# Layer 1 attention: inverse on two lanes first, attention in the third lane's turns

**Trace summary.** The page is one execution under the profiler, slowest core; times in us unless marked ns, Lnnn a source line. Parts: engine busy times, 40 slices in busy tenths (PEclk is TensorE's granted clock), DMA queues, the critical chain, the costliest instruction groups (busy, mean ns, idle before and its releaser), DMA issues.

```text
span 476.4 us, 7864 instructions
## 1 busy us (share of the span) xinstructions
PE 425.3 (89%) x2811; PEld 264.6 (56%) x2811; DVE 294.0 (62%) x666; ACT 233.5 (49%) x446; POOL 111.4 (23%) x137
## 2 busy tenths in 40 slices
PE   7979989999888988988798887999999998888896
PEld 5666222233232573374454455999799876752544
DVE  2989988786933454846778641665367445754572
ACT  1410767675777635726666444453553355432340
POOL 7201111111110110001543220664257233311000
PEclk9979999999999999999899788999999999888999
DMA  6381268300011000372165002000000000000000
GB/s 180 125 197 67 53 140 176 67 2 1 3 29 35 0 1 1 115 191 56 56 172 136 5 20 60 0 1 1 1 2 1 1 1 0 1 1 0 1 22 23
DMA packets 29339, 23.19 MB, mean 49 GB/s; under 512 B 14590, under 2 KB 26262, under 8 KB 29302
## 3 DMA queue, kind: packets, MB, share of 16 engines
q1 hardware_dynamic: 29302, 22.70, 18.6%
HBM read 17.23 MB, written 5.24 MB: 47 GB/s over the span
## 4 chain that ended last, share of the span: by engine, by line
PE 58%; DVE 14%; SPq 9%; DMA 6%; ACT 6%; issue 5%; POOL 0%; DVEq 0%; ACTq 0%; POOLq 0%
PE ps L964 8%; PE ps L972 8%; PE ps L534 5%; SPq L347 4%; PE ps L504 3%; PE ps L524 3%; SPq L303 3%; DMA KS<-parts_layer 3%; PE ps L670 2%; PE ps L952 2%; DVE negm L1089 2%; PE ps L846 2%; PE ps L899 2%; PE ps L935 2%; PE ps L687 1%
## 5 line engine op out<-in xcount | busy, mean ns | idle before, releaser
L1657 ACT ACTIVATE PT<-ps 128x512 f32<-128x512 f32 x128 | 69.1, 602 | 51.2 <-PE ps L524 51.0
L1089 DVE TENSOR_REDUCE negm<-ps 128x1 f32<-128x512 f32 x128 | 81.1, 681 | 17.1 <-PE ps L504 16.8
L1920 POOL TENSOR_TENSOR late<-late 128x544 f32<-128x544 f32 (+1 forms) x36 | 41.8, 1162 | 72.4 <-ACT late L1782 72.3
L964 PE MATMUL ps<-late 128*128 128x136 f32 x384 | 54.0, 285 | 0.9 <-DVE late L1489 0.8
L504 PE MATMUL ps<-KS,QS 72*128 72x512 bf16 x128 | 50.6, 395 | 4.6 <-DMA KS<-parts_layer 3.7
L964 PEld LDWEIGHTS ps<-late 128*128 128x128 f32 x384 | 49.5, 194 | 3.8 <-DVE late L1489 3.4
L1782 ACT ACTIVATE late<-ps 128x544 f32<-128x544 f32 x48 | 29.9, 624 | 43.9 <-PE ps L964 43.9
L524 PE MATMUL ps<-QS,KS 75*128 75x512 bf16 x128 | 47.1, 382 | 3.9 <-DMA QS<-negT 2.2
L1478 DVE SCALAR_TENSOR_TENSOR late<-ps,late 128x544 f32<-128x544 f32 (+1 forms) x36 | 22.8, 636 | 34.7 <-ACT late L1782 34.5
L972 PE MATMUL ps<-late 128*128 128x136 f32 (+1 forms) x288 | 40.7, 283 | 2.6 <-DVE late L1478 2.6
L972 PEld LDWEIGHTS ps<-late 128*128 128x128 f32 x288 | 38.1, 196 | 6.1 <-DVE late L1478 4.7
(11 more groups left out here) (249 smaller groups left out, 743.2 us busy)
## 6 DMA issues: line engine op xcount, KB each, us to landing
QS<-parts_layer SPq DMA_DIRECT2D x24, 120.0 KB
KS<-parts_layer SPq DMA_DIRECT2D x24, 120.0 KB
QS<-parts_layer SPq DMA_DIRECT2D x24, 96.0 KB
KS<-parts_layer SPq DMA_DIRECT2D x24, 96.0 KB
parts_layer<-early SPq DMA_DIRECT2D x16, 128.0 KB, 3.6
parts_layer<-QS SPq DMA_DIRECT2D x8, 160.0 KB, 1.8
parts_layer<-early SPq DMA_DIRECT2D x8, 160.0 KB, 1.9
xT<-in_xT SPq DMA_DIRECT2D x2, 256.0 KB, 3.0
```

What stands on the lines that cost most here:

```text
L964: r = mm(head_ps(l, j, 0, WA), Wl[l][:, j, 0:P], Wl[l][:, j, :], start=True, stop=True)
L1089: v.tensor_reduce(negm[:, g % 2, u:u + 1], bank(m % 3), AX.X, ALU.max, negate=True).then_inc(S["smax_done"], 1)
L1657: f(PT[:, k % 2 * 4 + n % GH, :], bank(3 + n % 3), ACT.Exp, scale=MAPS).then_inc(S["exp_done"], 1)
L1920: g_.tensor_tensor(Fl[l][:, :, at:WA], Wl[l][:, :, at:WA], W2l[l][:, :, at:WA], ALU.subtract).then_inc(S["f_ready"], 1)
```

**Starting point.**

| what | before |
|---|---|
| median of 3 runs | 476.39 us (474.88 to 478.92) |
| profiled execution, its own time | 478.41 us |
| its span | 476.4 us |
| mean granted TensorE clock | 0.96 |
| busy: TensorE matmul / VectorE / ScalarE / GpSimd | 425.3 / 294.0 / 233.5 / 111.4 us |

**Task.**

```python
kernel_1 = softmax(einsum('bhld,bhmd->bhlm', Q, K_lm))      # tokens x landmarks
kernel_2 = softmax(einsum('bhmd,bhnd->bhmn', Q_lm, K_lm))   # landmarks x landmarks
kernel_3 = softmax(einsum('bhmd,bhld->bhml', Q_lm, K))      # landmarks x tokens
K = kernel_2
V = K.swapaxes(-1, -2) / jnp.max(jnp.sum(K, axis=-2))       # one maximum over all heads and sequences
for _ in range(6):
    KV = K @ V
    V = 0.25 * V @ (13 * I - KV @ (15 * I - KV @ (7 * I - KV)))
X = (kernel_1 @ V) @ (kernel_3 @ values)
```

**Change tried.** The inverse begins with two lanes at ticks 0 and 2, which take the groups 0, 2, 5 and 1, 3, 6; the third lane takes groups 4 and 7 from tick 43. The scale is known before: the landmark scores of the second sequence (groups 4 to 7) are no longer taken from the bf16 stacks that come back by DMA but from fp32 data in SBUF, with queries masked for each head. Of the attention, groups 0 and 1 and the maxima of groups 2 and 3 stay ahead of the inverse; the rest of groups 2 to 7 goes to fixed ticks up to 44. The landmark exponents are written straight into the inverse's array, and column sums are read from PSUM without a copy. PSUM banks and buffers are assigned anew, and the scores of kernel_1 and the mixes move to later ticks. The diff, cut to its core:

```diff
+LANE_GROUPS = ((0, 2, 5), (1, 3, 6), (4, 7))
+LANE_FROM = (0, 2, 43)
-K1_TICKS = {t: n for n, t in enumerate((9, 11, 13, 15, 17, 19, 21, 23, 41, 42, 43, 44, 47, 48, 49, 50, 52, 54, 56, 58,
-                                        80, 81, 82, 83, 89, 91, 93, 95, 97, 99, 101, 103))}
-MIX_TICKS = {38: 0, 40: 1, 46: 2, 77: 3, 79: 4, 86: 5, 116: 6}
+MAX_BANKS = ((0, 1), (1, 3), (5, 6), (5, 6))
+MAX_TICKS = {t: tuple(range(32 + (t - 10) * 4 // 3, 32 + (t - 9) * 4 // 3)) for t in range(10, 34)}
+ROW_TICKS = {16: 4, 22: 5, 28: 6, 34: 7}
+SCORE_TICKS = {t: n for n, t in enumerate((*range(2, 10), *range(20, 24), *range(26, 30), *range(32, 36), *range(38, 42)), GH * AHEAD)}
+VALUE_TICKS = {7: 2, 11: 3, 25: 4, 31: 5, 37: 6, 42: 7}
+TURN_Y_TICKS = {9: 2, 13: 3, 27: 4, 33: 5, 39: 6, 44: 7}
+K1_TICKS = {t: n for n, t in enumerate((*range(43, 51), *range(56, 68), *range(83, 95)))}
+MIX_TICKS = {52: 0, 54: 1, 77: 2, 79: 3, 81: 4, 116: 5, 118: 6}
...
             def landmark_scores(g):
...
+                    q, k = (QL(0, h0 + j, PROD), KL(0, h0 + j, PROD)) if b == 0 else (masked[g - NG][:, j, :], qk1[3][:, T:LW])
+                    r = mm(ps[:, bk, tile(j)], q, k, start=True, stop=True)
...
+            def mask_queries(k):
+                v.tensor_tensor(masked[k], qk1[2][:, T:LW].rearrange("p (o m) -> p o m", o=1).to_broadcast([P, GH, LM]),
+                                headmask[:, GH * k:GH * k + GH].rearrange("p (h o) -> p h o", o=1).to_broadcast([P, GH, LM]),
+                                ALU.mult).then_inc(S["mask_ready"], 1)
...
             for tick in range(LAST_TICK):
...
+                for n in MAX_TICKS.get(tick, ()):
+                    maxima(n // (2 * GH), n % (2 * GH))
+                if tick in ROW_TICKS:
+                    free_bank7(tick)
+                    turn_maxima(ROW_TICKS[tick])
+                if tick in SCORE_TICKS:
+                    value_scores(SCORE_TICKS[tick] // GH, SCORE_TICKS[tick] % GH)
+                if tick in VALUE_TICKS:
+                    free_bank7(tick)
+                    landmark_values(VALUE_TICKS[tick])
+                if tick in TURN_Y_TICKS:
+                    free_bank7(tick)
+                    turn_values(TURN_Y_TICKS[tick])
```

More of the change, by code:

```diff
@@ L86 @@
 LANES = 3
+LANE_GROUPS = ((0, 2, 5), (1, 3, 6), (4, 7))
+LANE_FROM = (0, 2, 43)
+LANE = {g: lane for lane, groups in enumerate(LANE_GROUPS) for g in groups}
 STEPS = 1 + 2 * ITERS
@@ L93, in lane_step @@
     for lane in range(LANES):
-        n, rest = divmod(tick - 2 * lane, LANES)
-        if tick < 2 * lane or rest:
+        n, rest = divmod(tick - LANE_FROM[lane], LANES)
+        if n < 0 or rest:
             continue
-        g = n // STEPS * LANES + lane
-        return (g, n % STEPS) if g < G else None
+        return (LANE_GROUPS[lane][n // STEPS], n % STEPS) if n < len(LANE_GROUPS[lane]) * STEPS else None
     return None
@@ L191, in build @@
         bvb = sb("bvb", [P, P])
-        sums = sb("sums", [P, GH])
-        rsum = sb("rsum", [P, GH])
+        neg2, sums, rsum = (cw[:, 0, n, :].rearrange("p (g h) -> p g h", g=G) for n in range(3))
+        headmask = sb("headmask", [P, H])
         cmax = sb("cmax", [P, 3])
@@ L218, in build @@
         vd = view(early, 0, E0 * PD)
-        vu = view(early, 1024, C0, P)
-        hc = view(early, 2048, HC, T)
+        vu = view(early, 1088, C0, P)
+        hc = view(early, 2112, HC, T)
         act_sb = view(early, 2048, 2, T)
         gu_sb = view(early, 3072, 2, T)
-        w1 = view(early, 4096, HC, P)
-        w2 = view(early, 4608, B, HC, P)
+        w1 = view(early, 4160, HC, P)
+        w2 = view(early, 4672, B, HC, P)
         room = QS[:, 1, :].bitcast(F32)
@@ L229, in build @@
             k, words = n % 2, PARTS * LW // 2
[L230 to L233, removed]
+            buf, at = ((room, 0), (early, 4352))[n // 2]
+            parts1.append(buf[:, at + k * words:at + (k + 1) * words].bitcast(BF16).rearrange("p (i t) -> p i t", i=PARTS))
+            qk1.append(room[:, 2 * words + k * LW:2 * words + (k + 1) * LW] if n < 2 else view(late, 4096 + k * LW, LW))
+            res1.append(room[:, 2 * words + (2 + k) * LW:2 * words + (3 + k) * LW] if n < 2 else view(late, 1632 + k * LW, LW))
         AY = view(early, 0, B * H, WA)
@@ L260, in build @@
         Fl = [lane_tile(late, 8 * GW), lane_tile(late, 9 * GW), lane_tile(rows0[:].rearrange("p b k f -> p (b k f)"), 0)]
-        colsum = view(late, 0, 2, T)
+        k1_home = [PT[:, 0:4, :], PT[:, 4:8, :], view(room0, 2048, GH, T)]
         cos, sin, rot = PT[:, 0, :], PT[:, 1, :], PT[:, 2:4, :]
-        ek2 = featT[:, 0, :].rearrange("p (h m) -> p h m", h=GH)
+        masked = [buf.rearrange("p (h m) -> p h m", h=GH) for buf in (y0T[:, 0, :], y0T[:, 1, :], outT[:], featT[:, 0, :])]
         ysb = featT[:, 1, 0:P]
-        neg2 = sb("neg2", [P, GH])
         x3 = x
@@ L714, in maxima @@
                 h = g % NG * GH + u // 2
[L715 to L718, removed]
+                bk = MAX_BANKS[g // 2][n % 2]
+                if u == 0:
+                    pe.wait_ge(S["heads_in"][g % NG], landmark_stacks(b, g % NG))
+                if n >= 2:
+                    pe.wait_ge(S["m_done"], n - 1)
+                if g == AHEAD and u == 0:
+                    pe.wait_ge(S["l1k_ready"], B)
+                if g == NG and u == 0:
+                    pe.wait_ge(S["k2_exp"], GH * G)
                 if u % 2 == 0:
[L720 removed]
+                    r = mm(bank(bk), QL(b, h, PROD), KS1[b][0:PROD, h, 0:T], start=True, stop=True)
                 else:
                     for t in range(NT):
[L723 removed]
+                        r = mm(ps[:, bk, tile(t)], QS1[b][0:PROD, h, tile(t)], KL(b, h, PROD),
                                start=True, stop=True)
@@ L754, in landmark_values, with column_sums, free_bank7 @@
                 pe.wait_ge(S["k3_exp"], GH * (g + 1))
-                for kb in blocks:
+                for kb in range(NT):
                     for j in range(GH):
-                        r = mm(ps[32 * j:32 * j + VW, 4, 0:P], V[:, b, kb, h0 + j, :],
+                        r = mm(ps[32 * j:32 * j + VW, bk, 0:P], V[:, b, kb, h0 + j, :],
                                PT[:, g % 2 * 4 + j, tile(kb)], start=(kb == 0), stop=(kb == NT - 1))
[L759 to L768, removed]
+                r.then_inc(S["yv_ps"], 1)
+            def column_sums(*groups):
+                for g in groups:
+                    pe.wait_ge(S["m_done"], 2 * GH * AHEAD)
+                    pe.wait_ge(S["a_ready"], g + 1)
+                    if g == NG:
+                        pe.wait_ge(S["col_done"], 1)
+                    k = g % NG * 32
+                    mm(ps[k:k + 32, 0, :], ones[:, 0:32], AY[:, GH * g:GH * g + GH, 0:P], start=True, stop=True
+                       ).then_inc(S["col_ps"], 1)
             def turn_values(g):
                 pe.wait_ge(S["yv_sb"], g + 1)
-                pe.wait_ge(S["col_copy"], g + 1)
-                pe.wait_ge(S["n_copy"], min(g + 3, G))
-                nc.tensor.transpose(ps[:, 5, 0:P], ysb[:], ident[:]).then_inc(S["ytr_ps"], 1)
+                if g == 0:
+                    pe.wait_ge(S["n_copy"], AHEAD)
+                elif g == 1:
+                    pe.wait_ge(S["n_copy"], NG)
+                nc.tensor.transpose(ps[:, 7, 0:P], ysb[:], ident[:]).then_inc(S["ytr_ps"], 1)
+            def free_bank7(tick):
+                pe.wait_ge(S["n_copy"], NG + before(ROW_TICKS, tick))
+                pe.wait_ge(S["yv_sb"], AHEAD + before(VALUE_TICKS, tick))
+                pe.wait_ge(S["y_ready"], AHEAD + before(TURN_Y_TICKS, tick))
             up0(0, 0)
@@ L838, in _ @@
             maxima(1, 5)
+            landmark_scores(3)
             maxima(1, 6)
@@ L842, in _ @@
             turn_maxima(1)
-            def squares(g):
+            column_sums(0)
+            value_scores(0, 0)
+            column_sums(1, 2)
+            value_scores(0, 1)
+            column_sums(3)
+            landmark_scores(4)
+            value_scores(0, 2)
+            landmark_scores(5)
+            maxima(2, 0)
+            value_scores(0, 3)
+            landmark_scores(6)
+            maxima(2, 1)
+            maxima(2, 2)
+            landmark_values(0)
+            landmark_scores(7)
@@ new lines, in _ @@
+            for u in range(3, 2 * GH):
+                maxima(2, u)
+            turn_values(0)
+            turn_maxima(2)
+            value_scores(1, 0)
+            maxima(3, 0)
+            column_sums(4)
+            value_scores(1, 1)
+            maxima(3, 1)
+            column_sums(5)
+            value_scores(1, 2)
+            maxima(3, 2)
+            column_sums(6)
+            value_scores(1, 3)
+            maxima(3, 3)
+            column_sums(7)
+            maxima(3, 4)
+            landmark_values(1)
@@ new lines, in squares @@
+            def squares(g):
+                pe.wait_ge(S["y_ready"], g + 1)
+                if g < 2:
```

(161 more changed lines are left out.)

179 lines of the change are left out of this document (98 added, 81 removed).

**Forecast.** TensorE was taken to bound the kernel from layer 1's attention on, VectorE becoming the new limit. The sum 21 - 2.8 - 4 - 3 - 1 gave about 10 us won: 466 us, range 453 to 479.

**Effect.** Change in run time: +4.0%.

The changed kernel takes 495.76 us (median of 4 runs, 494.9 to 500.11); the kernel before takes 477.65 us in the runs beside it. The ratio is 1.0397, with a 95% interval of 1.0345 to 1.0449: the change makes the kernel slower by 4%. The profiled execution took 496.4 us. Times are medians of all executions; a ratio is taken over the executions that no slow state disturbed, against the kernel before in the same session, so it need not equal the quotient of two medians.

A forecast was written before the change was run, and what follows sets the result against it.

The forecast's parts named there:

- Of the 21 us I let 1 us remain elsewhere: Layer 1's attention and the inverse's two-lane end: of about 21 us TensorE loss, only 1 us stays outside the priced terms.
- the thin end: Between 400 and 420 us, only two inverse lanes still run: 3.0 us idle, 1.8 us lost to the clock.
- 4 of stall on VectorE: Ticks 10 to 33: 4 us of stall, with 37 us of VectorE work against an estimated 33 us on TensorE.
- VectorE in the ticks: Ticks 10 to 33: VectorE is the new limit, 37 us of maxima, lane steps, small copies and divisions.
- Rows that come late: Score products of the late attention groups: 3 us lost to rows that arrive late.
- The strongest way to a slower kernel: Six late groups each hold the lanes for rows: 30 us, not 3, about 493 us; slower by over 1%: 0.15.
- The fp32 landmark scores: Second sequence: four sets of eight matmuls near 1.1 us replace four near 0.4 us, adding some 2.8 us.

**Why the prediction was wrong.**

**The main cause.** The change gives TensorE about the same work (201 us at full clock from the first sequence's queries to the inverse's end, before and after) and more waits in one in-order queue: 36.8 us idle there in place of 22.3, and 17.1 us lost to the lower clock in place of 11.7. With the early landmark scores of groups 1 to 3 put back in all queues the kernel took 488.06 us, 7.7 us less than the changed one; with three quarters of the late maxima's columns and the rows of the late value scores left out besides, it took 481.55 us, 6.5 us less again and 1.0032 (0.999 to 1.0074) of the kernel before. Those two steps take back as much as the change lost. The second is a bound, since it leaves out work that the kernel before does too. By the profiles the second step shortened the two-lane ticks, from the inverse's first step to the first scores of kernel_1, by 12.0 us; the part behind the inverse gave 4.4 us of that back at a lower clock, and the part ahead of layer 1's queries, which no edit touches, took 3.5 us more.

**The step that failed: "Of the 21 us I let 1 us remain elsewhere".** The prediction took the idle and slow time of the old attention and of the thin end, 21 us, as a stock that the new order would use up but for 7 us of new waits in the ticks (4 of stall on VectorE, 3 of late rows) and 1 us elsewhere. In ticks 10 to 33, which it looked at, the price was near: TensorE was idle for 7.4 us there, at full clock, 1.5 us of it for late rows. But the stock was not used up. Counted from the second sequence's queries to the inverse's end, a longer stretch than the prediction's, TensorE lost 29.6 us in the kernel before (17.9 idle, 11.7 to the clock) and 40.7 us in the changed one; of these, 33.3 us lie outside ticks 10 to 33. Between the second sequence's queries and the inverse's first step it lost 8.3 us idle and 7.3 us to the clock; in the other two-lane ticks 5.2 and 6.2 us. At the end, with three lanes in place of two, it was still idle for 5.5 us between 392 and 445.6 us, most of it because the normalization of the first sequence (3.3 us) and its choice of experts (1.2 us) stood in VectorE's queue between the lane steps.

**A part of the change was not priced.** The diff also moves the landmark scores of groups 1 to 3 of the first sequence ahead. The prediction says nothing of it. That stretch became 9.4 us longer: TensorE stood 4.14 us at group 1's scores for a stack in flight, then worked at the lower clock until about 221.5 us. Putting group 1 back on its own gave 495.04 us, no gain that can be told: in the profiled execution its exponents held up the gelu behind them, and the clock fell behind another wait; one execution took 488.07 us. The whole order gave back 7.6 us in that stretch. Nor does the prediction price the new PSUM banks, two in place of three for the maxima products and one in place of two for the value scores; 6.1 us of the waits in the two-lane ticks stand at them.

**VectorE in the ticks: the time right, the limit only in part.** The prediction counted 37 us of work on VectorE for ticks 10 to 33 and called it the new limit; they took about 38 us (287.75 to 325.8 us). But VectorE was busy for only 30.7 us of them and TensorE for 30.7 us as well: they waited for each other in turn. With three quarters of the late maxima's columns left out VectorE had 11 us less to do there, and the ticks took 3.7 us less. The other ticks, up to the first scores of kernel_1, took 30 us more, and they were in no term of the sum.

**Rows that come late: the waits right, what follows them not.** Forecast 3 us; the two waits were 1.49 and 1.38 us. Behind the second the clock was low from about 334 to 345 us, some 5 us of work lost. The strongest way to a slower kernel named these rows, with the lower clock, and a time of 493 us. The time was near by luck, since most of the loss lay at other places: two of the six late groups waited, and leaving out the rows alone gave 491.73 us (ratio 1.0302, inside the noise of the changed kernel's), with 5.5 us won behind the second wait and 4.1 us lost at a lower clock in the ticks ahead.

**The fp32 landmark scores: right.** Forecast 2.8 us; four sets took near 1.0 us each in place of four near 0.2 us, some 3 us. The masks that they need cost little: making one mask in place of four shortened the part ahead of the inverse by 2.3 us, nearly all of it by a higher clock, and left the kernel at 496.83 us.

**Left open.** The kernel without the waits leaves out work on VectorE, so it bounds what they cost and is no better version. Whether this order can beat the old one with all its work was not tried, nor the changed order with the old number of PSUM banks. The part ahead of the inverse kept its loss in that kernel too (8.2 us idle, 7.4 us to the clock, in a dozen waits of at most 1.2 us), and its cause was not tested beyond the masks. How much of each wait's cost is the wait and how much the clock behind it was not separated, and the stretches are read from one profiled execution of each kernel.

**What to carry to other kernels.**

Idle time on the busiest engine is not a stock that moved work can draw on: first list what ends each wait, and see whether the new order ends it sooner. In an in-order queue, work "done early" that waits for a transfer holds up all that stands behind it. When it is moved back, its place in every engine's queue is worth a look: here one piece moved on its own gave no clear gain, and the whole order 7.7 us. Measure a cut from the point where it first acts, and not over the stretch that it lies in: over the two-lane ticks two cuts seemed to give 2.3 and 1.4 us alone and 12.0 us together, but from where they act they gave 3.7 and 5.5 us alone; the rest was a lower clock in the ticks ahead of them.

**What the runs showed of the hardware.**

The lower of TensorE's two clocks (1.2 in place of 2.4 GHz) came behind waits of little more than 1 us too: the part ahead of the inverse had a mean granted clock of 0.82 in four of the kernels, with no wait there over 1.5 us. The length of a single wait did not tell. In the changed kernel the clock stayed full behind 1.41 us at 248.0 us and behind 1.49 us at 303.8 us, and fell behind 1.15 us at 256.1 us, which followed waits of 0.94, 0.26 and 0.21 us:

```profile
...
247.98 1.13 PE L725 MATMUL ps<-late,outT 128*128 128x128 f32 x8 [1.41 <-ACT early L1743]
...
256.13 0.37 PE L756 MATMUL ps<-ident,negm 128*20 128x128 f32 x1 [1.15 <-DVE early L1390]
256.30 0.63 PE L771 MATMUL ps<-QS,KS 75*128 75x128 bf16 x4
...
```

The same kernel's executions differ along with the clock: with group 1's scores moved back they ran from 488.07 us at a mean clock of 0.972 to 495.32 us at 0.955. The Trainium skill, "TensorE: Matmul & The Clock Gate", section "A second HAM failure mode: psum-queue depth-cycling", describes short idle times between groups of matmuls that make the clock swing between its two levels, for a bf16 kernel that cycles through PSUM banks; these traces agree, with 0.82 in a stretch of waits of 0.3 to 1.4 us.

One VectorE operation on the same shapes took 0.69 us with no GpSimd instruction beside it (with the early scores put back, at 233.27 us) and 1.89 us beside GpSimd. A mask on VectorE and what GpSimd did then, in the changed kernel:

```profile
...
243.81 1.89 DVE L1351 TENSOR_TENSOR outT<-late,headmask 128x512 f32<-128x512 f32 x1
...
```

```profile
...
243.41 3.54 POOL L1993 TENSOR_TENSOR late<-late,early 128x640 f32<-128x640 f32 x2
...
```

With one mask in place of four, and so no mask beside them, the two GpSimd operations took 2.88 us together. The Trainium skill, "GPSIMD Engine Reference", section "1. Specifications", says that GpSimd shares its SBUF interfaces with VectorE and contends with VectorE instructions that read two SBUF inputs; the masks do, and the trace agrees, with 1.89 against 0.69 us.
